# A pipelined wavelet, attention and recurrent kernel: another order of steps in each slot, later weight splits, and a direct move of the pixels within SBUF

## The diff under test

Each engine's list is rotated and reordered. Among the moves: on TensorE, PV_2 goes behind X, XT2 behind PV_1 and SUM behind S2_9; on VectorE, XT1 comes after M_10, M_11 and NEG, CLO after SHIFT2 of the next slot, STATS1 after M_1, SOFTMAX after C_1; on ScalarE, V after XT2; on SyncE, PAIR stands ahead of SPILL. At the start GpSimd splits the Q, K and V weights, waits for the end of the first pair's inverse transform, splits four more, computes the first image's variance term, and then splits the last three; TensorE's first Q waits for three splits, its first F for all. The pair goes from tok_x to hidden by eight DMAs within SBUF, `scratch` is gone, and the next pixels are loaded when these moves have landed. The move waits for the residuals stored up to then.

```diff
--- before.py
+++ after.py
@@ -83,15 +83,17 @@
 
 
 
-PE_ORDER = """XT1 PV_3' S1_10' S1_11' Q MT K S2_0 S2_1 WO S2_2 S2_3 V S2_4 PV_0 S2_5 S2_6 SUM XT2 PV_1 S2_7 S1_0 S1_1
-    S2_8 F S1_2 PV_2 S1_3 S2_9 I S1_4 G S1_5 S2_10 S1_6 X S1_7 S2_11 S1_8 S1_9""".split()
-ACT_ORDER = """CHI' XT1 HALF_1' Q MT K Q2 E_0 E_1 K2 E_2 E_3 V E_4 LN2 E_5 EXP3 XT2 E_6 HALF_0 E_7 E_8 E_9 F I G LN1
-    E_10 X E_11""".split()
-DVE_ORDER = """XT1 M_10' M_11' NEG HALF_1' Q DOTS_0 DOTS_1 Q3 DOTS_2 K WO STATS2 DOTS_3 K3 SHIFT2 DOTS_4 LOGITS XT2 M_0
-    M_1 HALF_0 M_2 M_3 C_0 SOFTMAX STATS1 M_4 M_5 SHIFT1 C_1 M_6 M_7 M_8 M_9 CLO""".split()
-POOL_ORDER = """FWD_0 FWD_1 BWD_0 FWD_2 FWD_3 BWD_1 BWD_2 FWD_4 FWD_5 FWD_6 FWD_7 FWD_8 FWD_9 BWD_3 FWD_10 BWD_4 BWD_5
-    BWD_6 FWD_11 BWD_7 BWD_8 BWD_9 BWD_10 BWD_11 BWD_12 BWD_13 BWD_14 BWD_15 RSTD2 RSTD1""".split()
-SP_ORDER = """MT P_0 P_1 P_2 SPILL PAIR""".split()
+PE_ORDER = """K' S2_0' S2_1' WO' S2_2' S2_3' V' S2_4' S2_5' PV_0' S2_6' S2_7' PV_1' XT2' S2_8' S1_0' S2_9' SUM' S1_1' F'
+    S1_2' S1_3' I' S2_10' S1_4' S1_5' S2_11' G' S1_6' S1_7' X' S1_8' PV_2' S1_9' XT1 S1_10' S1_11' PV_3' MT
+    Q""".split()
+ACT_ORDER = """Q2' K2' E_1' E_2' E_3' E_4' E_5' LN2' E_6' E_7' XT2' V' E_8' E_9' F' HALF_0' E_10' EXP3' I' E_11' G' LN1' X'
+    XT1 CHI' HALF_1' MT Q K E_0""".split()
+DVE_ORDER = """DOTS_2' DOTS_3' DOTS_4' XT2' M_0' LOGITS' M_1' STATS1' M_2' M_3' SHIFT1' C_0' HALF_0' M_4' M_5' M_6' M_7'
+    C_1' SOFTMAX' M_8' M_9' M_10' M_11' NEG XT1 HALF_1' Q K DOTS_0 WO STATS2 Q3 DOTS_1 K3 SHIFT2 CLO'""".split()
+POOL_ORDER = """BWD_1' BWD_2' BWD_3' FWD_1' BWD_4' BWD_5' FWD_2' FWD_3' BWD_6' BWD_7' BWD_8' BWD_9' BWD_10' FWD_4' FWD_5'
+    FWD_6' BWD_11' FWD_7' BWD_12' FWD_8' BWD_13' FWD_9' FWD_10' BWD_14' FWD_11' BWD_15' RSTD2' RSTD1' BWD_0
+    FWD_0""".split()
+SP_ORDER = """MT P_0 P_1 P_2 PAIR SPILL'""".split()
 JOB_BANK = {"XT1": 2, "Q": 1, "K": 2, "WO": 0, "V": 1, "SUM": 2, "XT2": 0, "F": 1, "I": 2, "G": 0, "X": 2}
 LATE = "'"
 FRONT, BACK = ("XT1", "Q", "K", "V"), ("WO", "XT2", "F", "I", "G", "X")
@@ -125,6 +127,18 @@
     return job_number(JOB_BANK[job], t, job)
 
 
+def body_and_place(step):
+
+    place = [name.rstrip(LATE) for name in SP_ORDER].index(step)
+    return int(SP_ORDER[place].endswith(LATE)), place
+
+
+def spills_before(t):
+
+    (spill_late, spill_at), (pair_late, pair_at) = body_and_place("SPILL"), body_and_place("PAIR")
+    return t + pair_late - spill_late - (spill_at > pair_at) - 1
+
+
 class Slot:
 
 
@@ -172,7 +186,7 @@
         body(Slot(t))
 
 
-def build(nc, x, weights, tok_w, tok_b, col_b, bo, halves, out, scratch, spill):
+def build(nc, x, weights, tok_w, tok_b, col_b, bo, halves, out, spill):
     ctx = ExitStack()
     with ctx:
         def sb(name, shape, dt=F32):
@@ -284,7 +298,6 @@
         dots_done = sem("dots_done")
         tok_small = sem("tok_small")
         tok_exp_done = sem("tok_exp_done")
-        rec_out = sem("rec_out")
         hidden_in = [sem("hidden_in_even"), sem("hidden_in_odd")]
         stage_full = [sem("stage_full0"), sem("stage_full1"), sem("stage_full2")]
         stage_emptied = [sem("stage_emptied0"), sem("stage_emptied1"), sem("stage_emptied2")]
@@ -491,19 +504,17 @@
         BEFORE_FIRST = Slot(-1)
 
 
-        def store_pair(sp, p_value):
-            sp.dma_start(scratch[bass.ds(p_value, 1)].rearrange("o p x -> (o p) x"), tok_x[:, :]).then_inc(rec_out, 16)
-
-        def load_hidden(sp, p_value, first_image, of_pair=range(2)):
-
-            pair = scratch[bass.ds(p_value, 1)].rearrange("o (i b ch) (r c) -> (o i) b r ch c", i=2, ch=2, c=BC)
+        def move_hidden(sp, first_image, of_pair=range(2)):
+
+            blocks = P // BR
             for i in of_pair:
                 for tile in range(TILES):
-                    blocks = P // BR
                     off = (first_image % RING + i) * IMG + tile * D
                     for ch in range(2):
+                        first = (i * TILES + tile) * 2 * blocks + ch
                         sp.dma_start(hidden[:, bass.ds(off + ch * BC, BC)],
-                                     pair[i, tile * blocks:(tile + 1) * blocks, :, ch, :]).then_inc(hidden_in[i], 16)
+                                     tok_x[first:first + 2 * blocks - 1:2, :].rearrange("b (r c) -> b r c", c=BC))\
+                          .then_inc(hidden_in[i], 16)
 
         HIDDEN_DMAS = TILES * 2 * 16
 
@@ -520,17 +531,18 @@
             sp.dma_start(w_raw[:, WF:], weights[:, WF:len(SPLIT)]).then_inc(ffn_in, 16)
             sp.dma_start(w_all[:, :, :, :], weights[:, len(SPLIT):]).then_inc(rest_in, 16)
             sp.wait_ge(tok_step, TOK_STEPS)
-            store_pair(sp, 0)
-            sp.wait_ge(rec_out, 16)
-            load_hidden(sp, 0, 0, [0])
+            move_hidden(sp, 0)
+            for i in range(2):
+                sp.wait_ge(hidden_in[i], HIDDEN_DMAS)
             sp.dma_start(tok_x[:, :], x[1]).then_inc(tok_in, 16)
-            load_hidden(sp, 0, 0, [1])
 
             def slot_dmas(now):
                 slot = now
                 if slot.pair and slot.par == 0 and slot.t > 0:
 
                     p_value = slot.at(lambda t: t // 2 + 1)
+                    for i in range(2):
+                        wait(sp, hidden_in[i], slot, lambda t: HIDDEN_DMAS * (t // 2 + 1))
                     pixels = x[p_value] if slot.k is None else x[bass.ds(p_value, 1)].rearrange("o p x -> (o p) x")
                     sp.dma_start(tok_x[:, :], pixels).then_inc(tok_in, 16)
                 for name, n, slot in now.steps(SP_ORDER):
@@ -550,19 +562,16 @@
                                 if blocks[b] == part:
                                     sp.dma_start(stack[b:QK_ROWS:len(blocks), slot.par].rearrange("r h t -> r (h t)"),
                                                  parts[:, part].rearrange("p m t -> p (m t)")).then_inc(sem_, 16)
-                    if name == "SPILL" and slot.back and (slot.k is not None or slot.t - 2 < RING):
+                    if name == "SPILL" and slot.back and slot.t - 2 < RING:
 
                         emptied(sp, slot, "WO")
                         sp.dma_start(spill[bass.ds(slot.at(lambda t: t - 2), 1)].rearrange("o p x -> (o p) x"),
                                      residual(slot, 2)).then_inc(spilled, 16)
                     if name == "PAIR" and slot.pair and slot.par == 1:
-                        if slot.k is not None:
-                            wait(sp, spilled, slot, lambda t: 16 * (t - 1))
+                        if slot.t + 1 >= RING:
+                            wait(sp, spilled, slot, lambda t: 16 * min(spills_before(t), RING))
                         tok_wait(sp, slot, TOK_STEPS)
-                        p_value = slot.at(lambda t: t // 2 + 1)
-                        store_pair(sp, p_value)
-                        wait(sp, rec_out, slot, lambda t: 16 * (t // 2 + 2))
-                        load_hidden(sp, p_value, slot.at(lambda t: t + 1))
+                        move_hidden(sp, slot.at(lambda t: t + 1))
 
             all_slots(sp, slot_dmas)
 
@@ -605,12 +614,18 @@
             for par in range(2):
                 pool.memset(k_stack[QK_ROWS:S2_ROWS, par, :, :], 1.0).then_inc(pads_set, 1)
             pool.wait_ge(pads_set, 4)
-            for first, end, arrived in ((WQ, WF, qkv_in), (WF, len(SPLIT), ffn_in)):
-                pool.wait_ge(arrived, 16)
+            def split_weights(first, end):
                 for w in range(first, end):
                     pool.wait_ge(w_hi_ready, w + 1)
                     pool.tensor_tensor(w_lo[:, w], w_raw[:, w], w_hi[:, w], ALU.subtract).then_inc(w_lo_ready, 1)
+
+            pool.wait_ge(qkv_in, 16)
+            split_weights(WQ, WF)
+            pool.wait_ge(ffn_in, 16)
+            tok_wait(pool, FIRST_PAIR, TOK_STEPS)
+            split_weights(WF, UF)
             ln_rstd(pool, BEFORE_FIRST, 0)
+            split_weights(UF, len(SPLIT))
 
             def slot_pool(now):
                 for name, n, slot in now.steps(POOL_ORDER):
@@ -998,7 +1013,7 @@
                     if job == "Q":
                         emptied(pe, slot, "XT1")
                     if slot.k is None and slot.t == 0:
-                        pe.wait_ge(w_lo_ready, len(SPLIT))
+                        pe.wait_ge(w_lo_ready, WF)
                     by_feature(job, WQ if job == "Q" else WK)
                 elif job == "V":
                     begin(slot, job)
@@ -1014,6 +1029,8 @@
                 elif job in "FIG":
                     begin(slot, job)
                     if job == "F":
+                        if slot.k is None and slot.t == 2:
+                            pe.wait_ge(w_lo_ready, len(SPLIT))
                         emptied(pe, slot, "XT2")
                         wait(pe, c_lo_ready, slot, lambda t: t - 1)
                     g = "FIG".index(job)
@@ -1163,8 +1180,7 @@
     arrays = _lay_out(inputs)
```

(3 more changed lines are left out.)

## The program it belongs to

```python
def tok(x):                    # three Haar levels, band weights, inverse
    img = x[..., 0]; details = []; cur = img
    for _ in range(3):
        cur, h, v, d = _dwt2(cur); details.append((h, v, d))
    aw = sigmoid(cur.reshape(B, -1) @ Wa + ba)
    rec = cur * aw[:, :, None]
    for (h, v, d), (Wd, bd) in zip(reversed(details), det_params):
        w = softmax(stack([h, v, d], axis=1).reshape(B, -1) @ Wd + bd)
        rec = _idwt2(rec, h * w[:, 0], v * w[:, 1], d * w[:, 2])
    return rec

def attn(x):                   # 16 heads of 16 features, causal
    q, k, v = (split_heads(x @ W.T) for W in (Wq, Wk, Wv))
    p = softmax(where(causal, q @ k.T * scale, -inf))
    return merge_heads(p @ v) @ Wo.T

def ffn(x):                    # the image number is the time step
    def step(c, xt):
        ft = sigmoid(xt @ wf.T + c @ uf.T + bf)
        it = sigmoid(xt @ wi.T + c @ ui.T + bi)
        gt = tanh(xt @ wc.T + c @ uc.T + bc)
        return ft * c + it * gt, None
    c_final, _ = scan(step, c0, x)
    return tanh(x @ wo.T + c_final @ uo.T + bo)

h = tok(x)
h = h + attn(layernorm(h))
h = h + ffn(layernorm(h))
```

## Where the time went without the edit

| | before |
|---|---|
| median of 3 runs | 664.84 us (664.84 to 666.62) |
| profiled execution's own time | 664.49 us |
| its span | 662.5 us, granted TensorE clock 0.943 of full |
| busy: TensorE, VectorE, ScalarE, GpSimd | 505.2, 507.3, 302.1, 207.2 us |
| chain of waits, share by engine | VectorE 43%, TensorE 40%, ScalarE 4%, GpSimd 4%, DMA 2% |
| mean of the eight 34 us stretches from 216 to 488 us | TensorE 30.0, VectorE 28.8 us busy |
| eight S1 matmuls of one slot, and of the slot two later, on the chain | at 254.31 and 323.01 us |

### Its profile

How to read it: one execution, slowest core, us unless ns; L and a number is a source line. 1 busy time by engine, 2 the same in 40 slices (tenths; PEclk the granted TensorE clock), 3 DMA queues, 4 the chain that set the end, 5 groups by cost and what they waited for, 6 DMA issues and landing times.

```text
span 662.5 us, 12757 instructions
## 1 busy us (share of the span) xinstructions
PE 505.2 (76%) x4600; PEld 414.0 (62%) x4600; DVE 507.3 (77%) x1661; ACT 302.1 (46%) x628; POOL 207.2 (31%) x294
## 2 busy tenths in 40 slices
PE   0034777989898979897889889987989898796620
PEld 0032545868686867686778677776878687665620
DVE  7827578777988798879887889788978787733187
ACT  1211435464446454555545454645465555352243
POOL 7750623252316221714170517051520000000034
PEclk9997869999999999999999999999999999898675
DMA  6123244033302421151205130513040303011025
GB/s 277 66 77 95 68 125 113 1 90 120 86 29 80 130 64 50 50 160 38 76 19 159 45 87 1 159 34 97 1 140 21 98 1 97 14 52 63 1 79 174
DMA packets 47627, 52.04 MB, mean 79 GB/s; under 512 B 5456, under 2 KB 42960, under 8 KB 47312
## 3 DMA queue, kind: packets, MB, share of 16 engines
q1 hardware_dynamic: 47568, 51.26, 25.4%
HBM read 15.33 MB, written 10.49 MB: 39 GB/s over the span
## 4 chain that ended last, share of the span: by engine, by line
DVE 43%; PE 40%; issue 6%; ACT 4%; POOL 4%; DMA 2%; DVEq 1%; ACTq 0%; POOLq 0%
PE stage L953 25%; DVE row_max L866 9%; PE pv L1095 4%; PE s L1048 4%; DVE row_inv L891 4%; DVE tok_x L402 3%; DVE c L840 2%; POOL ln L473 2%; PE s L1076 2%; PE stage L947 2%; DVE ln L478 2%; ACT xn L486 2%; PE s L1073 2%; POOL ln L471 2%; DVE hidden L803 1%
## 5 line engine op out<-in xcount | busy, mean ns | idle before, releaser
L731 ACT ACTIVATE probs<-s 128x512 f32<-128x512 f32 x192 | 109.6, 598 | 71.8 <-PE s L1076 71.5
L471 POOL TENSOR_TENSOR ln<-mv,eps 128x2 f32<-128x2 f32 x32 | 12.8, 401 | 405.4 <-DVE mv L465 405.4
L866 DVE TENSOR_REDUCE row_max<-s 128x2 f32<-128x512 f32 x128 | 83.1, 680 | 27.9 <-PE s L1048 27.9
L953 PE MATMUL stage<-xt_hi,w_hi 128*128 128x256 f32 x320 | 98.4, 308 | 4.5 <-DVE xt_lo L848 2.2
L953 PE MATMUL stage<-xt_hi,w_lo 128*128 128x256 f32 x320 | 91.8, 287 | 0.0
L953 PE MATMUL stage<-xt_lo,w_hi 128*128 128x256 f32 x320 | 91.6, 286 | 0.0
L1073 PE MATMUL s<-mask_kq,ident_b 128*128 128x256 bf16 (+1 forms) x192 | 61.2, 319 | 25.1 <-DMA q_stack<-max_rows 21.6
L1048 PE MATMUL s<-k_stack,q_stack 96*128 96x256 bf16 (+1 forms) x512 | 75.4, 258 | 4.7 <-DMA k_stack<-k_parts 2.2
L1076 PE MATMUL s<-q_stack,k_stack 98*128 98x256 bf16 (+1 forms) x512 | 73.0, 249 | 0.0
L874 DVE CUSTOM_DVE_ANT_0 s<-s,mask_qk 128x128 f32<-128x128 f32 x256 | 65.2, 326 | 9.8 <-issue 8.8
L702 ACT ACTIVATE gate<-stage,gate_b 128x256 f32<-128x256 f32 x96 | 40.2, 472 | 67.5 <-PE stage L953 67.5
(11 more groups left out here) (128 smaller groups left out, 1227.3 us busy)
## 6 DMA issues: line engine op xcount, KB each, us to landing
q_stack<-q_parts SPq DMA_DIRECT2D x96, 128.0 KB, 2.4
k_stack<-k_parts SPq DMA_DIRECT2D x96, 128.0 KB, 2.4
tok_x<-x_in SPq DMA_DIRECT2D x8, 512.0 KB, 3.6
scratch<-tok_x SPq DMA_DIRECT2D x8, 512.0 KB, 3.1
hidden<-scratch SPq DMA_DIRECT2D x64, 64.0 KB, 2.3
out<-xo SPq DMA_DIRECT2D x16, 256.0 KB, 2.1
spill<-hidden SPq DMA_DIRECT2D x8, 256.0 KB, 2.4
q_stack<-spill SPq DMA_DIRECT2D x2, 1024.0 KB, 5.5
```

The costliest lines, as they stand in the source:

```text
L471: eng.tensor_tensor(ln[:, 0, :], mv[:, :, 1], eps[:, :], ALU.add).then_inc(eps_done[which], 1)
L731: act.activation(probs[:, n % PROB_RING, :], s2[:, n % 2, :], ACT.Exp, scale=SCALE)\
L866: dve.tensor_reduce(row_max[:, 1, 2 * n - 8:2 * n - 6], s1[:, n % S1_RING, :].rearrange("p (h k) -> p h k", h=2), AX_X, ALU.max)\
L953: last = pe.matmul(dst, lhs, rhs, start=(n == 0), stop=(n == len(terms) - 1))
```

## Expected

The prediction took the serial start and then slots of about 34.4 us, paced by step order between TensorE and VectorE, as the bound. It summed 665 - 8.5 (start) - 8 (slots) + 1 (softmax) to 649 us, range 638 to 659 us.

## Measured

The edit saved 5.8% of the run time.

| | before | after |
|---|---|---|
| median of 4 runs | 665.32 us (664.84 to 666.62) | 626.24 us (624.65 to 628.09) |
| ratio after to before, 95% interval | | 0.9421 [0.9392, 0.9449] |
| profiled execution's own time, span | 664.49, 662.5 us | 628.09, 625.9 us |
| first transposes of XT1, slot 0 | 42.92 us | 33.46 us |
| XT1 of slot 2 | 98.46 us | 90.83 us |

The kernel is 39.1 us faster; the forecast was 16. The spans differ by 36.6 us, and the starts of XT1 on TensorE's timeline divide them: 9.5 us before slot 0, 1.8 us given back in slots 0 and 1 (98.46 - 42.92 = 55.5 us against 57.4), 25.6 us in the eleven slots from 2 on, 3.3 us behind slot 13.

The account below looks back on a forecast made before the run.

Parts of the forecast that it names:

- the direct move: Start of the kernel: without the store in front of the loads, VectorE's idle time for the pixels falls by 2.7 us.
- The start: Everything before the first product: held-back splits and the pixels' shorter way, less a later second pair, save 8 to 9 us.
- Holding back the seven later weight splits: Start: VectorE's inverse transform, free of GpSimd's splits, shrinks from 18.8 to 31.5 us to 5.5 us of work, saving 7.2 us.
- slots 0 and 1 gave 1.8 us back: Slot 0: the second pair's pixels are fetched later relative to the rest, which may cost 1 to 2 us.
- the four splits ahead of the first variance: Start, on GpSimd: they take some 5.5 us, about as long as move and statistics, so they hide.
- The slots: All sixteen slots: low state split off VectorE's run before XT1, score maxima together; 0.5 us a slot, 8 us saved.
- The softmax term: Slots with an inverse transform: the later softmax uses up GpSimd's 5.35 us idle before the second variance; costs 1 us in all.
- The strongest other way: Later softmax makes GpSimd's inverse transform overrun the second variance, 3 us in seven slots (21 us), orders save nothing: about 677 us.

## Review

### Why the prediction was wrong in size

The main cause of the measured 39.1 us (665.32 to 626.24, ratio 0.9421 [0.9392, 0.9449]) is that the step lists of all engines, changed together and joined by the direct move within SBUF, shorten a steady slot from 34.36 to 32.03 us: 25.6 of the 36.6 us by which the profiled spans differ. The shorter start gives about 9.5 us before slot 0, 7.6 by slot 2.

- **The start: right in its steps, a little too large in all.** Holding back the seven later weight splits was to save 7.2 us of VectorE's inverse transform, the direct move 2.7 us. The transform ended 6.9 us earlier (24.7 for 31.5 us), VectorE's wait for the pixels fell by 2.8 us (6.98 to 4.18), the first transposes came 9.5 us earlier, and slots 0 and 1 gave 1.8 us back, as forecast (1 to 2). That the four splits ahead of the first variance hide was right: GpSimd waited 0.23 us for the mean there. With nothing but this start and the moves the kernel took 659.5 us, 4.9 us less than before by the medians (7.4 us by its profiled execution, the fastest of five), so the 8 to 9 us forecast for the start were somewhat too much.
- **The slots: the step that failed.** The prediction gave the reordered lists 0.5 us a slot, 8 us over sixteen slots, for one VectorE instruction of 0.69 us that leaves the run ahead of XT1 and for the score maxima that stand together. Measured were 2.33 us a slot. The waits that it named, of weight loads for the maxima, fell only from 22.2 to 17.7 us, and those of matmuls for them from 12.4 to 6.1. The term was mis-sized because it left out TensorE's own waits in the trace before: 21.6 us (and 24.7 of weight loads) for the DMA that brings the rows of score maxima, 1.1 to 1.4 us in each slot, and 1.5 us in each even slot for the dot products. The new lists put MT, the transpose of these maxima, ahead of Q, so that Q and K cover the transpose, ScalarE's copy and the DMA, and put SUM, which adds up the dot products, behind XT2, S1_0 and S2_9. Of the waits for the rows 2.7 us were left, in the drain; of those for the dot products, 0.2 us beside the 13.3 us of the start. Idle time ahead of matmuls fell from 3.84 to 2.09 us a slot.
- **No single move carries it.** Moving PV_3 and MT ahead of Q in the old lists, against the very wait just named, made the kernel 684.7 us, moving SUM alone (with the steps of VectorE and ScalarE that hang on it) 671.9 us. VectorE's new list with the others old took 706.5 us, its old list, as far as the others allow it, with the others new 714.3 us. In the changed kernel, putting only PV_3 and MT back into their old places cost 33.9 us (660.2), putting only VectorE's first dot products and Q3 back ahead of K and WO 32.9 us (659.2). In all six, the idle time is 3.6 to 5.5 us a slot, at another step each time.
- **Part of the loss of the partial changes is the clock.** With MT moved alone TensorE idled 0.21 us a slot less than before and was busy 1.86 us longer, with 59 us of eleven slots at 1.2 GHz instead of 3. With VectorE's list new or old against the others, the slot grew by 3.64 and 4.30 us over the kernel before, 2.04 and 2.89 of it longer busy time, with 62 and 89 us at 1.2 GHz.
- **Start and lists were added as if independent.** The sum treated the direct move as worth 2.7 us once. In the slots it is worth nothing with the old lists (34.38 us a slot with it) and much with the new ones, which ask for the pair right behind the second score maximum: the five lists alone, with the way through memory, took 652.7 us, a slot 32.93 us, and VectorE stood 2.7 to 3.8 us, 21.8 us in all, in each of seven odd slots, ahead of the statistics of a pair that had not landed; with the direct move too, it stood in two of them, 3.1 us in all.
- **The softmax term: right reading, no cost seen.** GpSimd was idle 5.35 us ahead of the second variance and the later softmax was to use that up, at 1 us. The slack did shrink, to 0.38 us, and no cost of it was seen. The strongest other way, an overrun of 3 us in each of seven slots, did not come.
- **Not settled.** 1.75 of the 2.33 us a slot are waits of TensorE that the trace shows; 0.51 us is shorter busy time (30.36 to 29.85), of which the clock, with 3 and 1 us at 1.2 GHz, explains little, and the rest was not traced. The new lists with the direct move but the old start were not run, so what the later splits give in slots 0 and 1 is open. Which other groups of steps are indispensable was not tried.

### What to carry to other kernels

When several in-order engines pass work around a loop, do not price a reordering by the length of the instruction that moves: list, slot by slot, what the busiest engine waits for, and ask for each wait whether every engine that feeds it moves too. A wait that one engine's list hides returns at the next engine whose list was left alone, so moves must be tried as a set, and a slower result of one part says nothing about the set. Look at the granted clock beside the waits: an order with less idle time in all, but with more of its waits long, was slower here. A latency with slack in one order (here the pair's way through memory) can be the limit in the next one, so remove it before judging the new order.

### What the runs showed of the hardware that was not expected

TensorE's granted clock fell with single waits of 1.5 to 3.1 us, and made the badly matched lists worse still. The lines of granted clock in 40 slices of the span, first with MT moved ahead of Q in the old lists (684.7 us), then with VectorE's list new and the others old (706.5 us):

```profile
PEclk9995878999999999998999999997999999989785
```

```profile
PEclk9987799999999989899999889998999999988775
```

In the kernels before and after, the clock was 1.2 GHz for 3 and 1 us of slots 2 to 12, and 2.4 GHz from there until the drain. In these two it fell 15 times each in the same slots, 59 and 62 us in all; with VectorE's list old and the others new it fell 16 times, 89 us. Each of these 46 falls, and of the 15 in the other runs, came within a wait of TensorE of 1.5 to 3.1 us or at most 1.9 us behind its end; each lasted 3.4 or 6.8 us. Not every such wait was followed by a fall: 15 of 17 with MT early, 1 of 9 in the kernel before. In the changed kernel and with the five lists alone no wait in these slots was over 1.4 us, and no fall began in them. What sets the waits with a fall apart from those without one was not found.

Small VectorE instructions were slow beside GpSimd's. The layer norm's shift on two elements a partition, first before, then after:

```profile
L478 DVE SCALAR_TENSOR_TENSOR ln<-mv,ln 128x2 f32<-128x2 f32 x32 | 13.2, 414 | 13.7 <-POOL ln L473 13.7
```

```profile
L491 DVE SCALAR_TENSOR_TENSOR ln<-mv,ln 128x2 f32<-128x2 f32 x32 | 6.1, 190 | 8.0 <-POOL ln L486 8.0
```

Before, GpSimd's wavelet steps began right behind the first variance, beside this instruction (0.72 to 1.12 us each time on the chain of waits between 180 and 480 us); after, they wait for the later softmax or pixels. With the five lists alone it was 183 ns too, so it belongs to the lists. VectorE's busy time fell by 7 us through this line; what that is worth on the path was not isolated.
